# Bringing node rows to the experts' queues by a TensorE sort and copies of the sync engine instead of GpSimd scatters

**Profiler page.** The page is one execution under the profiler, slowest core; times in us unless marked ns, Lnnn a source line. Parts: engine busy times, 40 slices in busy tenths (PEclk is TensorE's granted clock), DMA queues, the critical chain, the costliest instruction groups (busy, mean ns, idle before and its releaser), DMA issues.

```text
span 2409.9 us, 33596 instructions
## 1 busy us (share of the span) xinstructions
PE 1820.3 (76%) x9784; PEld 1180.1 (49%) x9784; DVE 1083.7 (45%) x5802; ACT 1089.9 (45%) x2562; POOL 1790.8 (74%) x1868
## 2 busy tenths in 40 slices
PE   3444576667888887787777777877877988888899
PEld 1212243434655554454444444544555655555698
DVE  8877433334555434434434434334434444444331
ACT  6777333223555543443443434443444444444343
POOL 7777777777777777777777777777777777777465
PEclk9999999997999998888888878888988988988899
DMA  7776333335555553545445454535455455555468
GB/s 239 232 227 199 105 105 112 112 114 191 160 159 158 160 189 116 155 121 184 118 116 189 118 188 119 191 114 158 152 192 158 116 191 157 171 175 187 133 235 323
DMA packets 139629, 394.13 MB, mean 164 GB/s; under 512 B 36117, under 2 KB 62741, under 8 KB 128806
## 3 DMA queue, kind: packets, MB, share of 16 engines
q0 software_dynamic: 89472, 243.63, 33.9%
q1 hardware_dynamic: 46276, 135.53, 16.0%
q10 hardware_dynamic: 3698, 12.80, 1.5%
HBM read 496.09 MB, written 40.76 MB: 223 GB/s over the span
## 4 chain that ended last, share of the span: by engine, by line
POOL 66%; issue 21%; PE 8%; DVE 2%; DMA 1%; ACT 1%; SPq 0%; POOLq 0%; DVEq 0%; ACTq 0%
POOL msg L660 62%; POOL rows_by_expert L686 4%; PE ps L1019 4%; PE ps L1007 3%; DMA msg<-normed,src_sb 1%; PE ps L989 1%; PE ps L907 1%; DMA hin<-rows_by_expert 0%; PE ps L916 0%; SPq L616 0%; DVE aggT L1095 0%; DVE aggT L1091 0%; PE ps L981 0%; DVE wsl L1188 0%; ACT hmid L824 0%
## 5 line engine op out<-in xcount | busy, mean ns | idle before, releaser
L660 POOL DMA_INDIRECT msg<-normed,src_sb x1457 | 1395.4, 958 | 444.0 <-issue 441.6
L907 PE MATMUL ps<-msg,onehot 128*32 128x256 f32 x3322 | 431.8, 502 | 390.4 <-DMA msg<-normed,src_sb 308.9
L1232 DVE TENSOR_TENSOR aggT<-aggT,ps 128x192 f32 x293 | 103.7, 354 | 902.2 <-PE ps L916 895.8
L786 ACT COPY pairs<-ps 128x256 f32<-128x256 f32 x293 | 111.9, 382 | 742.1 <-PE ps L907 732.2
L907 PEld LDWEIGHTS ps<-msg,onehot 128*32 128x32 f32 x3322 | 137.8, 127 | 571.7 <-DMA msg<-normed,src_sb 375.0
L1019 PE MATMUL ps<-wsl,hmid 128*128 128x256 f32 x1680 | 397.2, 391 | 1.8 <-ACT hmid L824 1.8
L989 PE MATMUL ps<-wsl,hTf 128*128 128x512 f32 x680 | 367.1, 690 | 0.0
L1019 PEld LDWEIGHTS ps<-wsl,hmid 128*128 128x128 f32 x1680 | 318.6, 195 | 71.1 <-issue 30.1
L916 PE MATMUL ps<-shift,pairs 128*128 128x96 f32 x1172 | 239.5, 337 | 94.2 <-ACT pairs L786 94.2
L824 ACT ACTIVATE hmid<-ps,wsl 128x128 f32<-128x128 f32 x840 | 230.3, 382 | 119.6 <-PE ps L1007 73.7
L916 PEld LDWEIGHTS ps<-shift,pairs 128*128 128x128 f32 x1172 | 193.7, 234 | 161.0 <-ACT pairs L786 157.2
(11 more groups left out here) (134 smaller groups left out, 2249.2 us busy)
## 6 DMA issues: line engine op xcount, KB each, us to landing
wsl<-in_wsecond SPq DMA_DIRECT2D x105, 1152.0 KB
wsl<-in_wfirst SPq DMA_DIRECT2D x105, 1028.0 KB
msg<-normed,src_sb POOLq DMA_INDIRECT x1457
xrow<-in_x SPq DMA_DIRECT2D x97, 128.0 KB, 2.3
wsl<-in_x SPq DMA_DIRECT2D x24, 512.0 KB, 4.1
normed<-wsl ACTq DMA_DIRECT2D x24, 512.0 KB, 3.2
hin<-rows_by_expert SPq DMA_DIRECT2D x89, 130.0 KB
msg<-in_x,src_sb POOLq DMA_INDIRECT x204
```

The costliest lines, as they stand in the source:

```text
L660: pool.indirect_dma_start(out=msg[:, m + j, :], out_offset=None, in_=x if t < RAW else ln_dram, in_offset=bass.IndirectOffsetOnAxis(ap=src ...
L786: nc.scalar.copy(pairs[:, t % 2, :], ps[:, t % 2, 0:D]).then_inc(s_pair, 1)
L907: last = nc.tensor.matmul(ps[h * QWIN:(h + 1) * QWIN, t % 2, 0:D], onehot[:, j, :], msg[:, j, :], start=i == 0, stop=i == QUARTERS[q][h] - 1)
```

**Old kernel.**

| what | value |
|---|---|
| time, median of 3 runs (lowest to highest) | 2415.2 us (2415.15 to 2416.56) |
| the profiled execution's own time | 2411.86 us |
| its span | 2409.9 us |
| PE (TensorE) busy | 1820.3 us, 76% |
| DVE (VectorE) busy | 1083.7 us, 45% |
| ACT (ScalarE) busy | 1089.9 us, 45% |
| POOL (GpSimd) busy | 1790.8 us, 74% |
| chain of work that ended last | POOL 66%, issue 21%, PE 8% |

**Reference program.**

```python
def reference(x, src, dst, edge_weight, W, b, gate_w, gate_b, w1, b1, w2, b2):
    h = layernorm(x)
    x = x + segment_sum(h[src] * edge_weight[:, None], dst, 12500) @ W.T + b
    h = layernorm(x)
    probs = softmax(h @ gate_w + gate_b)
    idx, prb = argmax(probs), max(probs)
    pos = rank of the node among the nodes of its expert
    kept = pos < C                      # C = ceil(1.25 * 12500 / 8)
    buf[idx, pos] = h                   # one queue of rows for each expert
    y = relu(buf @ w1 + b1) @ w2 + b2   # for each expert: 256 -> 1024 -> 256
    return x + nan_to_num(y[idx, pos] * prb * kept)
```

**Change tried.** For the first 94 of the 98 node tiles, GpSimd no longer scatters. VectorE builds a 128x128 permutation matrix from the ranks, TensorE multiplies the tile's rows by it, so that rows of one expert lie together, and ScalarE copies the sorted tile out of PSUM and stores it in DRAM (two such tiles are held, each followed by 128 pad rows). The sync engine then reads 16 numbers and begins eight copies from DRAM to DRAM, one for each expert: 128 rows (133 KB) from where the expert's run starts to where its queue ends. What a copy brings beyond the run is overwritten by a later copy. The copies of a tile wait for those of the tile before. Some events move in the fixed list, and the reserve that the compiler keeps for the descriptors of dynamic DMAs is given as 8192 bytes. GpSimd scatters only the last four tiles.

```diff
 FLAG_AT = 6
+BOUNCES = 2
+ENDS = 4
 CHECKS = 8
...
             continue
-        stage = [starts.get(t - s) for s in range(5)]
+        stage = [starts.get(t - s) for s in range(7)]
         for v, at in queue:
...
             events.append(("rb", stage[4]))
-        if stage[2] is not None:
-            events.append(("tn", stage[2]))
+        if stage[6] is not None and stage[6] < c - 1:
+            events.append(("cp", stage[6]))
+        if stage[3] is not None:
+            events.append(("lg", stage[3]))
         if stage[3] is not None:
...
             events.append(("rk", stage[3]))
-        if stage[2] is not None:
-            events.append(("lg", stage[2]))
         if not pending and queue and queue[0][1] + HOLD <= t + 1:
...
         events.append(("add", t))
+        if stage[4] is not None and stage[4] < c - 1:
+            events.append(("pm", stage[4]))
         if part and part[0] == "l1":
...
             events.append(("rb", c - 1))
+        if stage[2] is not None:
+            events.append(("tn", stage[2]))
         for v in plan_at.get(t, ()):
...
     assert not first and not second and not rows
+    assert [n for kind, *n in order if kind == "cp"] == [[n] for n in range(c - 1)]
     turned = sum(kind == "th" for kind, *_ in order)
...
     hbuf = nc.dram_tensor("rows_by_expert", (ROWS, ROW), F32).ap()
+    tiles_by_expert = nc.dram_tensor("tiles_by_expert", (BOUNCES * 2 * P, ROW), F32).ap()
+    COPIED = NT - 4
+    GATES = 16 * (5 + BOUNCES)
...
         slot_i = sb("slot_i", [P, XBUFS], I32)
+        perm = sb("perm", [P, P])
+        srow = sb("srow", [P, ROW])
+        ends_i = sb("ends_i", [1, ENDS, 2 * E8], I32)
         seen = sb("seen", [P, E8])
...
         s_padrow, s_pads = sem("s_padrow"), sem("s_pads")
+        s_put = [sem(f"s_put{u}") for u in range(2)]
+        s_moved, s_sorted, s_bounce = sem("s_moved"), sem("s_sorted"), sem("s_bounce")
         s_plan = sem("s_plan")
...
         def scattered(eng, n):
-            eng.wait_ge(s_scat[n % 2], 16 * (n // 2 + 1))
+            if n < COPIED:
+                eng.wait_ge(s_scat[n % 2], 16 * E8 * (n // 2 + 1))
+            else:
+                eng.wait_ge(s_put[n % 2], 16 * ((n - COPIED) // 2 + 1))
...
                 if n >= XBUFS:
-                    scattered(sp, n - XBUFS)
+                    sp.wait_ge(s_moved, n - XBUFS + 1)
                 sp.dma_start(xrow[0:r, n % XBUFS, 0:D], x[n * P:n * P + r, :]).then_inc(s_xt[n % XBUFS], 16)
...
                 sp.dma_start(dst, source).then_inc(s_gate, 16)
+            for b in range(BOUNCES):
+                sp.dma_start(tiles_by_expert[(2 * b + 1) * P:(2 * b + 2) * P, :], pads).then_inc(s_gate, 16)
             for b in range(LN_BUFS, BATCHES):
...
+            def copy_rows(n):
+                sp.wait_ge(s_route, n + 1)
+                ends, starts = (nc.values_load_multi_w_load_instructions(
+                    ends_i[0:1, n % ENDS, half * E8:(half + 1) * E8], engines=[mybir.EngineType.SP], min_val=0,
+                    max_val=most, skip_runtime_bounds_check_because="ends of queues and starts of runs lie in their buffers"
+                    )[1] for half, most in enumerate((ROWS - P, (2 * BOUNCES - 1) * P)))
+                if n:
+                    scattered(sp, n - 1)
+                sp.wait_ge(s_bounce, 16 * (n + 1))
+                for e in range(E8):
+                    sp.dma_start(hbuf[bass.ds(ends[e], P), :], tiles_by_expert[bass.ds(starts[e], P), :]
+                                 ).then_inc(s_scat[n % 2], 16)
             def pad_queues():
                 sp.wait_ge(s_padrow, 1)
+                scattered(sp, COPIED - 1)
                 for e in range(E8):
...
                     load_x(key[0] + 2)
+                elif kind == "cp":
+                    copy_rows(key[0])
                 elif kind == "hl":
...
                 pool.wait_ge(s_route, n + 1)
-                if n == 0:
-                    pool.wait_ge(s_gate, 80)
-                if n >= 2:
-                    scattered(pool, n - 2)
+                scattered(pool, n - 2 if n > COPIED else n - 1)
                 pool.indirect_dma_start(
                     out=hbuf, out_offset=bass.IndirectOffsetOnAxis(ap=slot_i[0:r, n % XBUFS:n % XBUFS + 1], axis=0),
-                    in_=xrow[0:r, n % XBUFS, :], in_offset=None).then_inc(s_scat[n % 2], 16)
+                    in_=xrow[0:r, n % XBUFS, :], in_offset=None).then_inc(s_put[n % 2], 16)
...
                 for n in routed.get(t, ()):
-                    if n < NT - 3:
+                    if COPIED <= n < NT - 3:
                         scatter(n)
...
+            def tile_rows(n):
+                act.wait_ge(s_moved, n + 1)
+                if n:
+                    act.wait_ge(s_bounce, 16 * n)
+                nc.scalar.copy(srow[:, :], ps[:, TR, 0:ROW]).then_inc(s_sorted, 1)
+                act.wait_ge(s_sorted, n + 1)
+                if n >= BOUNCES:
+                    scattered(act, n - BOUNCES)
+                first = n % BOUNCES * 2 * P
+                act.dma_start(tiles_by_expert[first:first + P, :], srow[:, :]).then_inc(s_bounce, 16)
             def expert_norm(v):
...
                     exponent(key[0])
+                elif kind == "pm":
+                    tile_rows(key[0])
                 elif kind == "hn":
...
                     pe.wait_ge(s_added, REAL)
+                elif n > COPIED:
+                    pe.wait_ge(s_route, n)
                 elif n:
-                    pe.wait_ge(s_route, n)
+                    pe.wait_ge(s_sorted, n)
                 for k in range(KD):
...
                 nc.tensor.matmul(bank[:, D + E8:D + 2 * E8], tri[0:r, :], choice, start=True, stop=True)
+                if n < COPIED:
+                    nc.tensor.matmul(bank[:, D + 3 * E8:D + 4 * E8], ones[0:r, :], rt[0:r, own(n), 4 * E8:5 * E8],
+                                     start=True, stop=True)
                 nc.tensor.matmul(bank[:, D + 2 * E8:D + 3 * E8], ones[0:r, :], choice, start=True, stop=True
                                  ).then_inc(s_rank, 1)
+            def move_rows(n):
+                pe.wait_ge(s_route, n + 1)
+                nc.tensor.matmul(ps[:, TR, 0:ROW], perm[:, :], xrow[:, n % XBUFS, :], start=True, stop=True
+                                 ).then_inc(s_moved, 1)
...
                     ranks(key[0])
+                elif kind == "pm":
+                    move_rows(key[0])
                 elif kind == "tf":
...
                 link(dve.tensor_reduce(best, eqr, AX_X, ALU.max))
+                if n < COPIED:
+                    link.mark(dve.tensor_scalar(eqr, rank8, best, None, ALU.is_lt))
                 dve.tensor_scalar(choice, rank8, best, None, ALU.is_equal).then_inc(s_choice, 1)
...
                 dve.wait_ge(s_rank, n + 1)
+                bank = ps[:, tr_bank(n), :]
+                if n < COPIED:
+                    inner, start = sc[:, 0, 5:6], sc[:, 0, 6:7]
+                    link.mark(dve.tensor_tensor(ends_i[0:1, n % ENDS, 0:E8], seen[0:1, :], qrow[0:1, :], ALU.add))
+                    link.mark(dve.tensor_scalar(ends_i[0:1, n % ENDS, E8:2 * E8], bank[0:1, D + 3 * E8:D + 4 * E8],
+                                                float(n % BOUNCES * 2 * P), None, ALU.add))
+                    link.mark(dve.scalar_tensor_tensor(out=l8, in0=bank[:, D + 3 * E8:D + 4 * E8], scalar=1.0,
+                                                       in1=choice, op0=ALU.mult, op1=ALU.mult, accum_out=start))
+                    link.mark(dve.scalar_tensor_tensor(out=eqr, in0=bank[:, D + E8:D + 2 * E8], scalar=1.0,
+                                                       in1=choice, op0=ALU.mult, op1=ALU.mult, accum_out=inner))
+                    link.wait()
                 link.mark(dve.tensor_tensor(p8, ps[:, tr_bank(n), D + E8:D + 2 * E8], seen[:, :], ALU.add))
...
                                                    in1=scale, op0=ALU.is_lt, op1=ALU.mult))
+                if n < COPIED:
+                    dve.tensor_scalar(perm[:, :], iota[:, 0:P], start, inner, ALU.subtract, ALU.is_equal
+                                      ).then_inc(s_route, 1)
+                    return
                 dve.scalar_tensor_tensor(out=slot_i[:, n % XBUFS:n % XBUFS + 1], in0=best, scalar=-float(QUEUE), in1=rank,
...
     )
-    nc = bacc.Bacc("TRN2", target_bir_lowering=False, num_devices=1)
+    nc = bacc.Bacc("TRN2", target_bir_lowering=False, num_devices=1, dynamic_dma_scratch_size=8192)
     args = {name: nc.dram_tensor(f"in_{name}", a.shape, mybir.dt.from_np(a.dtype), kind="ExternalInput").ap()
...
```

More of the change, by code:

```diff
@@ L585, in rows @@
                     sp.wait_ge(s_pads, 16 * E8)
-                    sp.wait_ge(s_gate, 80)
+                    sp.wait_ge(s_gate, GATES)
                 if v >= FULL:
@@ L941, in gnn @@
                 if n == 0:
-                    pe.wait_ge(s_gate, 80)
+                    pe.wait_ge(s_gate, GATES)
```

(2 more changed lines are left out.)

**Estimate beforehand.** GpSimd was taken to set the pace from the first node tile to the last gather. Removing 94 scatters saves 120 us, giving 2295 us; 10 to 15 us of lateness makes about 2307 us, range 2285 to 2355 us.

**After the run.** The kernel now needs 4.9% less time.

The changed kernel takes 2297.6 us (median of 8 runs, 2294.9 to 2299.9); the kernel before took 2415.7 us beside it. The ratio is 0.9509, with a 95% interval of 0.9499 to 0.952. The profiled executions have spans of 2409.9 and 2291.8 us, a difference of 118.1 us.

What follows compares the result with a forecast made beforehand.

Steps and rivals of the forecast that it cites:

- The main cause: First node tile to last gather: GpSimd sets the pace; 94 scatters removed at 1.28 us each give back 120 us.
- The feared slowdown: Gathers held up by copy traffic or descriptor reserve: some 1,400 gathers 95 ns longer, about 2428 us; chance of slower 0.14.
- 10 to 15 us for late rows and a late TensorE: Loss allowed for late rows and an occasionally late TensorE, taking the forecast from 2295 to about 2307 us.
- the stretch after the last gather: Expert visits after the last gather: claimed to stay as they are, with no time added or saved.
- TensorE's slack: TensorE behind GpSimd: some 13% slack, of which added sort work and the shorter period together take about 10.
- The sort's matmul: Added on TensorE for each tile: one matmul of about the 0.5 us of an aggregation matmul.
- The copies' share of the DMA engines: Copies on the sync queue: 100 MB read and written, some 12% on top of DMA engines used to 50%.

**Why the prediction was right.**

The prediction was 2307 us with a range of 2285 to 2355 us, and faster; 2297.6 us was measured.

- **The main cause, foreseen.** The kernel's time was set by GpSimd's list of indirect DMAs, and the change took 94 of them out. The prediction priced each at 0.98 us busy and 0.30 us before the next, 120 us in all. With 94 scatters put back into GpSimd's list, to a spare tensor, and the sort and copies kept, the kernel took 2418.7 us against 2297.6, and the last gather started at 2220.1 us instead of 2094.2. Those scatters took 94.2 + 28.6 = 122.8 us of GpSimd. The moved events and the descriptor reserve alone gave 2411.2 us against 2413.2 for the kernel before beside it.
- **GpSimd pays to begin an indirect DMA, not to move it.** A mean gather held GpSimd for 958 ns before, 954 ns after and 956 ns with every copy made twice, though the sync engine's queue took 16.0%, 30.2% and 42.5% of the DMA engines in these. The Trainium skill, "DMA: Bandwidth & Descriptors", section "SWDGE vs HWDGE vs iDMA", says that GpSimd computes its descriptors in software and that the sync engine's are made by hardware, which it calls a faster setup. The trace agrees as to the price, though the two are not the same DMA: 0.98 us for a scatter on GpSimd, 0.52 us for a copy begun by the sync engine. The same page, section "Issuing engines are not separate DMA queues", says that to begin DMAs on several engines saves only the time of beginning them, which is usually small beside the DMA. Here that time made the gain, 94 times 1.28 us, since the engine that began them was the one that set the pace.
- **The feared slowdown did not come.** The prediction named as the strongest way to a slower kernel that the copies or the descriptor reserve would make each gather 95 ns longer, for 2428 us. A gather went from 958 to 954 ns.
- **Where the sum was off: 10 to 15 us for late rows and a late TensorE, and nothing for the end.** None of the 10 to 15 us was seen in the loop: the last gather started 126.7 us earlier, of which the scatters and their gaps are 120.7 and somewhat shorter gathers 5.7. GpSimd waited 3.0 us in all for VectorE to free a place in the ring (2.4 before), and copies of half the bytes gave 2296.5 us, no measurable difference. The prediction also left the stretch after the last gather as it was, and that stretch grew by 8.6 us, since eight copies stood in the sync engine's list ahead of the last two tiles' input loads. With those loads moved ahead of the copies the kernel took 2289.6 us, and the stretch went from 197.6 us back to 189.2, where it had been 189.0. That the forecast came within 9 us is in part luck: the 8.6 us at the end, which it had not foreseen, stand in for the 10 to 15 us in the loop, which did not come, and the 5.7 us of shorter gathers, not foreseen either, work the other way.
- **TensorE's slack, nearly right.** The prediction had TensorE use 10 of its 13% of slack, about half for the sort and half for the shorter period. It waited for gathered rows for 194.5 of 1,500 us before (13.0%) and for 17.1 of 1,400 us after (1.2%): 12 points are used. In single traces of 1,400 us the moved events and the reserve alone left 149.8 us (10.7%), and the changed kernel with the scatters put back, so with the old period, 94.7 us (6.8%). So the moved events took some 2 points, which the prediction had not reckoned, the sort with its copies some 4, and the shorter period some 6. The sort's matmul was put at the 0.5 us of an aggregation matmul; but one record of 0.47 to 0.50 us is half of one, as 3322 records for 1661 gathered tiles show. The sort has 188 records for 94 tiles, with a median of 412 ns, so some 0.82 us for each tile.
- **The copies' share of the DMA engines** was put at 12 points and measured at 14 (16.0% to 30.2%). It is free only up to a point: with every copy made twice the kernel took 2346.6 us, as the rows of the expert visits came late between 600 and 900 us.

**What to carry to other kernels.**

Where one engine's list sets the pace, count its instructions and give each its busy time and the gap before it; a piece of that list that another engine can do was worth that sum here, 120.7 us for 94 scatters, though the other way moves 100 MB more each way and needs more instructions. Then see how much slack the engine behind it has: TensorE's 13% fell to 1%, so the next such step may not pay in full (that was not tried). When work moves to an engine that begins DMAs in order, look at what now stands behind it at the end of the loop: a load that stood behind eight copies there cost 8.6 us.

**What the runs showed of the hardware that was not expected.**

TensorE's granted clock was low early in the loop of the changed kernel, and that did not slow GpSimd, which sets the pace. These are the stretches of the changed kernel between 300 and 500 us (busy us of PE, PEld, DVE, ACT and POOL with instructions in brackets, granted clock, DMA share, GB/s):

```profile
300.00:400.00 100.00, 67.42 (x338) 44.63 (x338) 44.86 (x240) 36.40 (x69) 75.90 (x80) 0.67 0.61 178
400.00:500.00 100.00, 69.42 (x342) 45.20 (x342) 44.15 (x236) 36.71 (x70) 75.92 (x80) 0.62 0.67 198
```

and of the kernel before:

```profile
300.00:400.00 100.00, 67.61 (x298) 40.39 (x302) 36.74 (x182) 30.02 (x56) 76.01 (x79) 1.00 0.37 108
400.00:500.00 100.00, 64.85 (x286) 38.61 (x280) 34.77 (x175) 33.41 (x61) 76.23 (x79) 1.00 0.39 112
```

The granted clock was 0.67 and 0.62 instead of 1.00, so partly 1.2 and partly 2.4 GHz. TensorE, 30 to 50% busy in the page's slices up to there, was about two thirds busy in both kernels; GpSimd began 80 DMAs in each 100 us against 79. The dip does not need the sort: the kernel before with only its event order and reserve changed had it too. This is the clock in the 40 slices of its page, in tenths; from 301 us on it is near 0.5, so mostly 1.2 GHz, for four slices:

```profile
PEclk9999955556999988898888988888988988988899
```

The clock also differs between executions of one kernel, so that one trace of each cannot tie the dip to a change. In 19 executions of the kernel before, timed beside the runs, the mean granted clock lay from 0.848 to 0.912, and the time did not follow it: an execution at 0.912 took 2411.6 us and one at 0.852 took 2411.4 us. What brings the dip on was not tried.
